# A four-bit feed-forward stage written as one unrolled program together with its norm

**Profiler page.** How to read it: one execution, slowest core, us unless ns; L and a number is a source line. 1 busy time by engine, 2 the same in 40 slices (tenths; PEclk the granted TensorE clock), 3 DMA queues, 4 the chain that set the end, 5 groups by cost and what they waited for, 6 DMA issues and landing times. The chain is left out here.

```text
span 2259.6 us, 36073 instructions
## 1 busy us (share of the span) xinstructions
PE 1847.0 (82%) x11864; PEld 1447.4 (64%) x11895; DVE 1671.6 (74%) x4305; ACT 1160.8 (51%) x2187; POOL 1019.4 (45%) x908
## 2 busy tenths in 40 slices
PE   4888877968888799858997997889983679999845
PEld 3666664746666677626775885667872467777724
DVE  7899965778999787676777776667767656776775
ACT  3777753237777565525555553335542156666321
POOL 4898951238989465513555661003651321111013
PEclk9999989979999899978997998998996889999977
DMA  3000000000000043307333430004420010000000
GB/s 122 1 1 1 1 12 1 3 1 1 1 1 1 1 119 115 91 0 157 118 105 67 135 121 30 1 1 115 123 95 0 0 48 2 1 2 1 1 0 19
DMA packets 57186, 91.45 MB, mean 40 GB/s; under 512 B 8664, under 2 KB 19736, under 8 KB 56880
## 3 DMA queue, kind: packets, MB, share of 16 engines
q1 hardware_dynamic: 57008, 89.25, 14.2%
HBM read 87.34 MB, written 1.88 MB: 39 GB/s over the span
## 5 line engine op out<-in xcount | busy, mean ns | idle before, releaser
L1033 POOL TENSOR_TENSOR unit_hid_low<-unit_hid,unit_hid_high 128x512 fp32r<-128x512 f32 x272 | 352.6, 1297 | 279.0 <-ACT unit_hid_high L1209 279.0
L792 DVE SCALAR_TENSOR_TENSOR pk_chosen<-bank,pk_least,pk_sums 128x1024 f32<-128x1024 f32 x256 | 326.0, 1275 | 45.4 <-issue 35.9
L657 ACT COPY pk_sums<-bank 128x1024 f32<-128x1024 f32 x256 | 261.2, 1021 | 124.6 <-PE bank L555 124.2
L555 PE MATMUL bank<-pk_pick,pk_sim_both 128*128 128x512 f32 x512 | 191.1, 456 | 104.9 <-DVE pk_chosen L792 104.9
L471 POOL TENSOR_TENSOR pk_chosen<-pk_chosen 128x1024 f32<-128x1024 f32 (+1 forms) x126 | 265.9, 2113 | 13.6 <-DVE pk_chosen L792 13.6
L1090 PE MATMUL bank<-unit_x_high,units_high 128*128 128x512 f32 x544 | 221.5, 407 | 20.5 <-DVE unit_hid L1345 7.3
L1091 PE MATMUL bank<-unit_x_low,units_high 128*128 128x512 f32 x544 | 217.3, 400 | 0.0
L1092 PE MATMUL bank<-unit_x_high,units_low 128*128 128x512 f32 x544 | 217.1, 399 | 0.0
L1209 ACT CAST unit_hid_high<-unit_hid 128x512 fp32r<-128x512 f32 x272 | 166.9, 614 | 60.3 <-DVE unit_hid L1356 30.8
L555 PEld LDWEIGHTS bank<-pk_pick,pk_sim_both 128*128 128x128 f32 x512 | 78.7, 192 | 163.2 <-DVE pk_chosen L792 127.3
L570 PE MATMUL bank<-ident,pk_chosen 128*128 128x128 f32 x1152 | 148.8, 275 | 0.0
(11 more groups left out here) (400 smaller groups left out, 4421.8 us busy)
## 6 DMA issues: line engine op xcount, KB each, us to landing
unit_comb<-comb_dram SPq DMA_DIRECT2D x136, 256.0 KB, 3.3
unit_comb<-comb_dram SPq DMA_DIRECT2D x272, 128.0 KB, 3.1
raw<-in_geglu_units SPq DMA_DIRECT2D x3, 774.0 KB, 6.5
raw<-in_swiglu_units SPq DMA_DIRECT2D x3, 768.0 KB, 9.6
dh_w<-in_de_w SPq DMA_DIRECT2D x1, 1024.0 KB, 6.2
out_x<-x_res SPq DMA_DIRECT2D x1, 1024.0 KB, 5.1
raw<-in_geglu_units SPq DMA_DIRECT2D x1, 967.5 KB, 9.9
raw<-in_swiglu_units SPq DMA_DIRECT2D x1, 960.0 KB, 11.6
```

The source lines that it names most:

```text
L555: ins = nc.tensor.matmul(sums_ps[:, 2 * b + e, :], both[:, i % 2, h, :], pk.pick[:, e * PK_K // 2:(e + 1) * PK_K // 2, :].rearrange("p i j ...
L657: nc.scalar.copy(sums_sb[:, b, :].rearrange("p (e n) -> p e n", e=2), sums_ps[:, 2 * b:2 * b + 2, :]).then_inc(sums_out.sem, 1)
L792: nc.vector.scalar_tensor_tensor(chosen[:, h, :].rearrange("p (e n) -> p e n", e=2), sums_ps[:, 2 * b:2 * b + 2, :], least2[:, i % 2, h:h ...
L1033: nc.gpsimd.tensor_tensor(hid_low[:, i % HB, :], hid[:, i % HB, :], hid_high[:, i % HB, :].bitcast(FP32), ALU.subtract).then_inc(hidden.se ...
```

**Old kernel.**

| what | us |
|---|---|
| median of 3 runs (2260.72 to 2265.7) | 2261.15 |
| the profiled execution's own time | 2261.28 |
| its span, first to last instruction | 2259.6 |
| first call of `fp4_ffn`, from L202 to the end of the last L2598 | 101.62 |
| second call | 100.71 |

**Computes.**

```python
x = x + 0.5 * _L3_ffn_ref(_layernorm(x, axis=-1), L3_ffn_w_gate, L3_ffn_w_up, L3_ffn_w_down)
x = x + _L3_attn_ref(...)
x = x + 0.5 * _L3_ffn_ref(_layernorm(x, axis=-1), L3_ffn_w_gate, L3_ffn_w_up, L3_ffn_w_down)

def fp4_quant_dequant(x):            # along the last dim, blocks of 16
    xb = x.reshape(shape[:-1] + (shape[-1] // BLOCK, BLOCK))
    scale = jnp.maximum(jnp.max(jnp.abs(xb), axis=-1, keepdims=True) / 6.0, 1e-12)
    idx = jnp.searchsorted(_MID, jnp.abs(xb / scale))
    return (_GRID[idx] * jnp.sign(xb / scale) * scale).reshape(shape)
def fp4_linear(x, w):
    return jnp.einsum('bsk,nk->bsn', fp4_quant_dequant(x), fp4_quant_dequant(w))
gate, y = fp4_linear(x, w_gate), fp4_linear(x, w_up)      # 128 -> 352
return fp4_linear(silu(gate) * y, w_down)                 # 352 -> 128
```

**Modification.**

`fp4_ffn` becomes one block with the norm in it and without loops.

- Norm: `Norm.moments` is split off `Norm.vector`, `roots_of` off `scales`. VectorE normalises tiles 0 to 2, ScalarE tiles 3 to 15; a one-element Silu follows on ScalarE.
- x is rounded in four groups of 512 columns: `round_x_up(g)` on VectorE with two scratch sets, `round_x(g)` (subtraction and product) on GpSimd, `turn_x(g)` through bank 7, `copy_x(g)`. Groups 0 to 2 come before the first hidden step on VectorE, group 3 after step 1 on all engines.
- `project` reads `k.xnT` itself; GpSimd's `take` and `xt` are gone. The semaphores of products, gate and hidden product count tiles instead of steps.
- `hq` has two buffers. `finish` is split: TensorE has `project(i + 2)`, `lower(i - 1)`, `turn_hidden(i)`, so the lowering comes a step later. `read_turned(i)` waits for `lower(i - 1)`, and signals after each tile.
- VectorE has `hide(i)` and then `add(i - 2)` in place of `add(i - 1)`. It rounds off the last step itself (`round_last`).

```diff
 def fp4_ffn(k, f4):
-    norm(k, turn=False)
+    GW = GT * P
+    ON_DVE = GT - 1
-        f_x = Fp4Scratch(k, ctx, NT * P)
+        n_ = Norm(k, ctx)
+        f_x = [Fp4Scratch(k, ctx, GW) for _ in range(2)]
...
         @block.gpsimd
-            def take(i):
-                pool.wait_ge(products.sem, products.at(i))
-                nc.gpsimd.tensor_copy(xt[:], k.xnT[:, bass.ts(i, S * P)]).then_inc(tiles.sem, 1)
+            def round_x(g):
+                f = f_x[g % 2]
+                pool.wait_ge(x_up.sem, x_up.at(g + 1))
+                nc.gpsimd.tensor_tensor(f.near[:], f.near[:], f.step[:].bitcast(FP32), ALU.subtract)
+                nc.gpsimd.drain()
+                nc.gpsimd.tensor_tensor(blocked(x_of(g)), blocked(f.near[:]), over(f.scale[:]),
+                                        ALU.mult).then_inc(x_rounded.sem, 1)
...
+            for g in range(3):
+                round_x(g)
+            for i in range(NS - 1):
+                round_hidden(i)
+                if i == 1:
+                    round_x(3)
...
         @block.tensor
             def project(i):
-                pe.wait_ge(tiles.sem, tiles.at(i + 1))
-                pe.wait_ge(hidden.sem, hidden.at(i))
+                pe.wait_ge(x_copied.sem, x_copied.at(i * S // GT + 1))
                 for j in range(S):
+                    if i >= 1:
+                        pe.wait_ge(hidden.sem, hidden.at(S * (i - 1) + j + 1))
...
+            turn_x(0)
             project(0)
+            turn_x(1)
+            turn_x(2)
             project(1)
-            with pe.Fori(0, NS - 2) as i:
-                project(i + 2)
-                finish(i)
-            finish(NS - 2)
-            finish(NS - 1)
+            for i in range(NS):
+                if i + 2 < NS:
+                    project(i + 2)
+                if i >= 1:
+                    lower(i - 1)
+                turn_hidden(i)
+                if i == 1:
+                    turn_x(3)
+            lower(NS - 1)
...
         @block.scalar
+            n_.roots_of(act)
+            for t in range(ON_DVE, NT):
+                nc.scalar.activation(k.xn[:, t, :], k.x[:, t, :], ACT.Identity, bias=n_.shift[:, t:t + 1],
+                                     scale=n_.rstd[:, t:t + 1]).then_inc(n_.xn_ready_act.sem, 1)
+            nc.scalar.activation(unused[:], k.ones[:, 0:1], ACT.Silu)
+            copy_x(0)
             gate(0)
+            copy_x(1)
+            copy_x(2)
             gate(1)
-            with act.Fori(0, NS - 2) as i:
-                gate(i + 2)
-                transposed(i)
-            transposed(NS - 2)
-            transposed(NS - 1)
+            for i in range(NS):
+                if i + 2 < NS:
+                    gate(i + 2)
+                read_turned(i)
+                if i == 1:
+                    copy_x(3)
...
         @block.vector
-            flat = k.xn[:].rearrange("p t d -> p (t d)")
-            fp4_round_up(nc, f_x, flat)
+            def round_x_up(g):
+                dve.wait_ge(n_.xn_ready_act.sem, n_.xn_ready_act.at((g + 1) * GT - ON_DVE))
+                if g >= 2:
+                    dve.wait_ge(x_rounded.sem, x_rounded.at(g - 1))
+                fp4_round_up(nc, f_x[g % 2], x_of(g)).then_inc(x_up.sem, 1)
...
+            n_.moments(dve)
+            for t in range(ON_DVE):
+                nc.vector.tensor_scalar(k.xn[:, t, :], k.x[:, t, :], k.mv[:, t, 0:1], n_.rstd[:, t:t + 1],
+                                        ALU.subtract, ALU.mult)
+            nc.vector.drain()
+            for g in range(3):
+                round_x_up(g)
+            for i in range(NS):
+                hide(i)
+                if i == 1:
+                    round_x_up(3)
+                if i == NS - 1:
+                    round_last(i)
+                if i >= 2:
+                    add(i - 2)
+            add(NS - 2)
             add(NS - 1)
```

More of the change, by code:

```diff
@@ L2506, in _, with turn_x @@
         @block.tensor
         def _(pe):
-            for g in range(NG):
+            def turn_x(g):
                 pe.wait_ge(x_rounded.sem, x_rounded.at(g + 1))
+                if g >= 1:
+                    pe.wait_ge(x_copied.sem, x_copied.at(g))
                 for j in range(GT):
-                    ins = nc.tensor.transpose(bank[g][:, j * P:(j + 1) * P], k.xn[:, g * GT + j, :], k.ident[:])
+                    ins = nc.tensor.transpose(bank[7][:, j * P:(j + 1) * P], k.xn[:, g * GT + j, :], k.ident[:])
@@ L2523, in project, with turn_hidden @@
[L2523 to L2528, removed]
+                        ins = nc.tensor.matmul(bank[2 * w + j][:, 0:F4_I], k.xnT[:, (i * S + j) * P:(i * S + j + 1) * P],
+                                               f4.up[:, w, :], start=True, stop=True)
+                    ins.then_inc(products.sem, 1)
+            def turn_hidden(i):
+                if i == NS - 1:
+                    pe.wait_ge(last_rounded.sem, last_rounded.at(1))
+                else:
+                    pe.wait_ge(h_rounded.sem, h_rounded.at(i + 1))
+                pe.wait_ge(h_t_out.sem, h_t_out.at(S * i))
@@ L2550, in _, with copy_x @@
+            lower(NS - 1)
         @block.scalar
         def _(act):
-            for g in range(NG):
+            def copy_x(g):
                 act.wait_ge(x_t.sem, x_t.at(g + 1))
-                nc.scalar.copy(k.xnT[:, g * 512:(g + 1) * 512], bank[g][:]).then_inc(x_copied.sem, 1)
+                nc.scalar.copy(k.xnT[:, g * GW:(g + 1) * GW], bank[7][:]).then_inc(x_copied.sem, 1)
             def gate(i):
-                act.wait_ge(products.sem, products.at(i + 1))
-                act.wait_ge(hidden.sem, hidden.at(i))
@@ L2560, in gate, with read_turned @@
                 for j in range(S):
-                    ins = nc.scalar.activation(sg[:, j, :], bank[j][:, 0:F4_I], ACT.Silu)
-                ins.then_inc(gated.sem, 1)
-            def transposed(i):
+                    act.wait_ge(products.sem, products.at(S * i + j + 1))
+                    if i >= 1:
+                        act.wait_ge(hidden.sem, hidden.at(S * (i - 1) + j + 1))
+                    nc.scalar.activation(sg[:, j, :], bank[j][:, 0:F4_I], ACT.Silu).then_inc(gated.sem, 1)
+            def read_turned(i):
@@ new lines, in hide @@
+            def hide(i):
+                for j in range(S):
+                    dve.wait_ge(gated.sem, gated.at(S * i + j + 1))
+                    nc.vector.tensor_tensor(h[:, j, :], sg[:, j, :], bank[2 + j][:, 0:F4_I],
+                                            ALU.mult).then_inc(hidden.sem, 1)
+                nc.vector.drain()
+                if 2 <= i:
+                    dve.wait_ge(h_rounded.sem, h_rounded.at(i - 1))
+                fp4_round_up(nc, f_h[i % 2], h[:].rearrange("p s d -> p (s d)")).then_inc(h_up.sem, 1)
@@ L2597, in add @@
-                xs = xs.rearrange("p t d -> p (t d)")
+                xs = k.x[:, i * S:(i + 1) * S, :].rearrange("p t d -> p (t d)")
                 nc.vector.scalar_tensor_tensor(xs, bank[6][:, 0:S * P], 0.5, xs, op0=ALU.mult,
                                                op1=ALU.add).then_inc(added.sem, 1)
[L2601 to L2620, removed]
+            n_.moments(dve)
+            for t in range(ON_DVE):
+                nc.vector.tensor_scalar(k.xn[:, t, :], k.x[:, t, :], k.mv[:, t, 0:1], n_.rstd[:, t:t + 1],
+                                        ALU.subtract, ALU.mult)
+            nc.vector.drain()
@@ L2623, in fp4_ffn @@
         sig.passed(NG)
-    for sig in (tiles, products, gated, hidden, h_up, h_rounded, h_t, h_t_out, out, added):
+    h_rounded.passed(NS - 1)
+    last_rounded.passed(1)
+    for sig in (h_up, h_t, out, added):
         sig.passed(NS)
+    for sig in (products, gated, hidden, h_t_out):
+        sig.passed(S * NS)
 DE_H, DE_D = 16, 64
```

92 lines of the change are left out of this document (45 added, 47 removed).

**After the run.** New time over old: 0.9899, so faster.

The changed kernel takes 2240.21 us (median of 4 runs, 2238.93 to 2241.52) against 2261.77 us before: ratio 0.9899, 95% interval 0.9885 to 0.9912. That is 21.6 us less; the forecast was 2241.6. Its profiled execution took 2241.52 us with a span of 2239.6.

What follows compares the result with a forecast made beforehand. VectorE, the busiest engine, bounds the calls and waits about 33 us in each. Its terms summed to 91.3 us a call against 101.62 and 100.71, saving 19.7: 2261.28 - 19.7 = 2241.6 us, range 2229 to 2252.

Steps and rivals of the forecast that it cites:

- The stall in place of the wait: Steady steps: without VectorE's 1.13 us wait, GpSimd holds its small scaling, a 0.72 us stall; step 7.7 to 7.32.
- Rival A: VectorE beside GpSimd: nothing is held, the 1.23 us scaling had another cause; 7.7 us a call less, 2226.2; chance 0.09.
- B: More held or late: GpSimd keeps both instructions together (2245.7), or additions wait and half-clock stretches add (2249.6); chance 0.16.
- The head: Call start: norm tiles shared with ScalarE, x groups of 5.1 us, first hidden product 17.7 us after L202, before 28.5.
- x's group 3: Rounding up after step 1, beside GpSimd's long subtraction and product: stalls of 0.86 and 0.85 us, ending at 38.6.
- Step 1: Second hidden step: waits for its gate at half clock until 26.9 us after L202, ends at 32.6.
- The terms I added for the gate: Step 1, second half's gate: 17.6 + 2.5 + 1.16 + 5.06 + 0.5 = 26.9 us.
- The 2 us for late additions: First additions, behind lowerings at half clock: late by 0 to 4 us, 2 taken, to 83.7.
- C: Slower: TensorE stays at half clock and is the bound, 9.53 us a step, 103.4 a call, 2265.8; chance 0.06.
- D: No gain: each step's hidden product waits for its gate because ScalarE has read_turned's waits ahead; 2259; chance 0.07.
- The tail: Call end: after the last rounding off, 6.05 us as before less 0.33, from 85.6 to 91.3.
- Unrolling: Four-bit stage's loops written out: no work added on the path; VectorE idled only 0.16 us at a loop wait.

Runs made afterwards that it cites:

- e2: The changed kernel with GpSimd's product of the hidden rounding off made twice into the same buffer; 2251.55 us, ratio 0.9959.
- e5: The changed kernel with block maxima and inverse scales in PSUM in hidden steps 4 to 7; 2234.66 us, ratio 0.9875.
- e1: The kernel before with its four hardware loops in the four-bit stage written out in Python; 2258.89 us, ratio 0.9988.
- e3: The changed kernel with the lowering back in the transposes' step and additions one step after the hidden product; 2237.65 us, ratio 0.9898.
- e4: The changed kernel with add(5) ahead of the last step's rounding off on VectorE; 2237.41 us, ratio 0.9901.
- e6: The changed kernel with the changes of e5 and e3 together; 2236.47 us, ratio 0.9894.
- e7: e3 with waits for products, gate and hidden product on both tiles of a step instead of each; 2240.22 us, ratio 0.9916.
- e8: The changed kernel with group 3 of x also ahead of the first hidden step; 2240.90 us, ratio 0.9913.
- e10: The changed kernel with all x first, maxima and inverse scales in PSUM throughout, project(1) before turn_x(3), and e4's order; 2218.71 us, ratio 0.9809.

**Why the prediction was right.**

**The stall in place of the wait** was right in place, and too small in size: L2374 took 1.09 us where 0.91 were forecast, a stall of 0.90 for 0.72. The step was near all the same, 7.24 for 7.32, since the rest of it took 6.34 and not 6.60: the addition starts 0.08 us ahead of the end of the rounding up instead of 0.07 behind it (2210.30 against 2209.49 + 0.89), and the reduction 1.04 us after the hidden product instead of 1.10. That the two errors cancel is luck. e2 and e5 show its cause from both sides. Rival A is out. Of B, GpSimd doesn't keep both instructions together: L2374 comes between them in each group of x.

**The head** was right: first product at 17.2 for 17.7, groups of 5.12. So was x's group 3, where L2374 took 1.11 and L2378 1.02.

**Step 1** was too dear. I had 26.9 for its second half; it came at 25.1:

```profile
2164.88 0.66 PE L2520 MATMUL bank<-ident,x_norm 128*128 128x128 f32 x4 [2.54 <-POOL x_norm L2492]
2165.38 6.78 PE L2529 MATMUL bank<-f_up,x_norm_t 128*128 128x352 f32 x16
...
2170.14 0.52 DVE L2619 TENSOR_TENSOR f_h<-f_sg,bank 128x352 f32<-128x352 f32 x1 [0.93 <-ACT f_sg L2580]
```

The transposes took 0.66 us and not the 1.16 of the idle head, and the products only in part the 5.06 of half clock: the mean granted clock was 0.76 from 2164.80 to 2172.00. Third product at 36.8 for 38.7. The terms I added for the gate give 26.8 and not 26.9, which changes nothing.

**The 2 us for late additions** were not there: no addition of steps 2 to 7 idled. Rivals C and D fail with it: the mean clock of the calls is 0.75 as before, most steady steps read 1.00 and some 0.76, and no hidden product of them waited for its gate.

**The tail** was too cheap, the one step that failed by its reasoning: I costed the end as before less 0.33 and didn't ask what add(5), queued behind `round_last`, holds up. From the last rounding off to the end are 7.0 us, forecast 5.7.

**Unrolling** at nothing was wrong by 1.3 to 3.2 us a call in e1. How much of it is in the changed kernel's calls no run shows: its steady step is set by VectorE and the stall, so e1's gain can't simply be added.

**The sum.** A call was forecast at 91.3 us and took 88.6 and 88.8: about 1.9 less up to the third product (0.5 of it in the head, the rest at step 1 and group 3), 2 less for the additions, 0.4 less in the steady steps, 0.3 more in step 2 and 1.3 more in the tail. The two calls saved 24.95 us, not 19.7. The profiled executions differ by only 19.8 us and the medians by 21.6, since the rest of the program, unchanged, took longer: 2058.95 us of the profiled execution before, 2064.14 after. The windows of before and then of the changed kernel over the stages ahead of the first call show it with the granted clock (the third column from the end):

```profile
957.70:1367.60 409.90, 355.22 (x1488) 277.51 (x1488) 292.45 (x613) 210.97 (x396) 195.47 (x167) 0.91 0.37 98
1367.60:1708.70 341.10, 292.83 (x1453) 226.54 (x1453) 232.29 (x561) 144.87 (x313) 91.99 (x75) 0.92 0.21 60
```
```profile
957.20:1370.10 412.90, 362.01 (x1488) 281.45 (x1488) 292.61 (x613) 210.83 (x395) 195.22 (x167) 0.89 0.34 97
1370.10:1712.90 342.80, 294.43 (x1453) 227.26 (x1453) 232.59 (x561) 145.04 (x313) 92.01 (x75) 0.91 0.20 60
```

The same matmuls, 4.7 us longer, at a clock 0.01 to 0.02 lower. In the profiled executions of the experiments this rest was 2058.7 (e1), 2064.1 (e2), 2064.4 (e3), 2059.6 (e4), 2066.9 (e5), 2065.4 (e6), 2059.5 (e7), 2059.8 (e8) and 2064.5 (e10). So it moves by up to 8 us between executions whatever the stage is. That my total was 1.4 us from the median is then in part luck: the mechanism was right, the steady step came out 0.08 us from it by two errors that cancel, the calls were mis-sized by 5 us in all, and this variation hid it. Whether the rest is longer with the change, or only was in this execution, stays open. The range was also a little narrower than I meant it to be: C, D and A, which it leaves out, had chances of 0.22 together, where I allowed 0.2.

**What to carry to other kernels.**

Before you count the removal of a wait as a gain, look what it has hidden: here the engine's next small instruction had come just after another engine let go, and 0.90 of the 1.13 us came back as a stall inside an instruction, which a profile counts as busy. Look for it as instructions of one line and shape with two durations, and compare their end with the end of another engine's instruction. By the rows, waits by tile take some 0.85 us off the chain of a step, and with 0.4 of these back (e7) a call was 0.9 to 2.4 us longer. The later lowering gained 0.7 to 1.8 us a call in the steps, and lost it again at the end: an addition moved back in the queue must be followed to who waits for it at the tail.

**What the runs showed of the hardware.**

- A VectorE scaling with both sides in SBUF doesn't run beside a GpSimd instruction that reads two SBUF operands: 0.19 us become up to 1.41 (e8; 1.09 in the changed kernel's steady steps, 1.23 before), ending 0.03 to 0.05 us after it. With the input in PSUM (e5) it took 0.20 us beside the same instruction.
- It holds the other way too: a VectorE instruction with two SBUF inputs that began 0.04 us earlier stretched GpSimd's product from 1.39 to 1.90 us (e2).
- In a gap of 0.13 to 0.14 us between two GpSimd instructions VectorE got in each time (x's groups, e2).
- Keeping block maxima and 44 inverse scales in PSUM cost next to nothing: the product that reads them took 0.89 us as from SBUF, and a step of e5 is 6.40 us where the changed kernel's less its stall is 6.34.
- The looped stage cost some 0.2 us a step against the same program unrolled (e1).
